# Five x buffers and another order of the first loads in a fused attention and ternary MLP layer

## The diff under test

Five x buffers stand in place of three (32 KB to 56 KB of `regB` become 16 KB to 56 KB). The first three chunk loads of the GpSimd queue wait for tiles 1, 2 and 3 to have landed (before, only the third waited, for tile 2), and the load of tile 4 waits for the fourth chunk. In job list -1 the transposes of tiles 0 and 1 stand ahead of chunks 0 and 1. All copies of chunks 0 and 1 are ScalarE's. For tiles 0 to 3 VectorE makes `x1b` with one tensor_scalar (subtract the mean, multiply by the root), and ScalarE makes only the root, which now has two buffers; tiles 4 to 15 are made by ScalarE as before.

```diff
@@ -46,10 +46,10 @@
     def turn(z, t):
         jobs[z] += [("t", t, 0), ("t", t, 1)]
 
+    turn(-1, 0)
     chunk(-1, 0)
-    turn(-1, 0)
+    turn(-1, 1)
     chunk(-1, 1)
-    turn(-1, 1)
     turn(-1, 2)
     turn(-1, 3)
     for z, c in ((0, 2), (0, 3), (1, 4), (2, 5), (3, 6), (4, 7)):
@@ -74,8 +74,8 @@
 
 
 def on_act(job):
-    kind, _, j = job
-    return kind == "t" or (kind == "w" and j % 2 == 0) or (kind == "o" and j % 2 == 1)
+    kind, c, j = job
+    return kind == "t" or (kind == "w" and c < 2) or (kind == "w" and j % 2 == 0) or (kind == "o" and j % 2 == 1)
 
 
 def evac_count(a, act):
@@ -90,6 +90,7 @@
         RAW.append(job[:2])
 RAW_NO = {c: i for i, c in enumerate(RAW)}
 NRAW = 4
+NX = 5
 
 
 YF = [(0, 0), (0, 1), (0, 2), (1, 0), (0, 3), (1, 1), (1, 2), (1, 3)] + [
@@ -197,7 +198,7 @@
 
         s_const = sem("const_in")
         s_raw = [sem(f"raw_loaded{i}") for i in range(NRAW)]
-        s_x = [sem(f"x_loaded{i}") for i in range(3)]
+        s_x = [sem(f"x_loaded{i}") for i in range(NX)]
         s_bn, s_mv, s_st = sem("x_bnstats"), sem("x_meanvar"), sem("x_negmean")
         s_sln, s_srs, s_snm = sem("x_ln"), sem("x_rstd"), sem("x_nmr")
         s_x1 = sem("x1_made")
@@ -274,7 +275,8 @@
         st_y = [small[:, 32 + 24 * i:56 + 24 * i] for i in range(2)]
         mv_y = small[:, 80:82]
         ln_y = small[:, 82:83]
-        ln_x, rs_x, nr_x = small[:, 170:171], small[:, 171:172], small[:, 172:173]
+        ln_x, nr_x = small[:, 170:171], small[:, 172:173]
+        rs_x = [small[:, 173 + i:174 + i] for i in range(2)]
         st_z, mv_z, nm_z = small[:, 84:108], small[:, 108:110], small[:, 110:111]
         ln_z, rs_z, nr_z = small[:, 111:112], small[:, 112:113], small[:, 113:114]
         r1 = small[:, 116:132]
@@ -291,7 +293,7 @@
         x1T = regA[:, :].bitcast(BF16).rearrange("p (g k t) -> p g k t", g=NG, k=16)
         vals = regB[:, :].bitcast(BF16).rearrange("p (k t) -> p k t", k=16)
         regBb = regB[:, :]
-        xin = [regBb[:, (32 + 8 * i) * KB:(40 + 8 * i) * KB] for i in range(3)]
+        xin = [regBb[:, (16 + 8 * i) * KB:(24 + 8 * i) * KB] for i in range(NX)]
         x1b = [regBb[:, (56 + 4 * i) * KB:(60 + 4 * i) * KB].bitcast(BF16) for i in range(2)]
         wf = [mb(16 * i, 8192).rearrange("p (k c) -> p k c", k=16) for i in range(2)]
         raw = [mb(32 + 4 * i, 2048) for i in range(NRAW)]
@@ -541,15 +543,26 @@
 
         def vector_program(ve):
             def stats_x(t):
-                ve.wait_ge(s_x[t % 3], DMA * (t // 3 + 1))
+                ve.wait_ge(s_x[t % NX], DMA * (t // NX + 1))
                 for i in range(4):
-                    ve.bn_stats(st_x[:, 6 * i:6 * i + 6], xin[t % 3][:, i * T:(i + 1) * T]).then_inc(s_bn, 1)
+                    ve.bn_stats(st_x[:, 6 * i:6 * i + 6], xin[t % NX][:, i * T:(i + 1) * T]).then_inc(s_bn, 1)
                 ve.wait_ge(s_bn, 4 * (t + 1))
-                if t >= 2:
-                    ve.wait_ge(s_snm, t - 1)
+                if 2 <= t < 6:
+                    ve.wait_ge(s_srs, t - 1)
+                    ve.wait_ge(s_x1, t - 1)
+                elif t >= 6:
+                    ve.wait_ge(s_snm, t - 5)
                 ve.bn_aggr(mv_x[t % 2], st_x).then_inc(s_mv, 1)
                 ve.wait_ge(s_mv, t + 1)
                 ve.tensor_scalar(nm_x[t % 2], mv_x[t % 2][:, 0:1], -1.0, None, op0=ALU.mult).then_inc(s_st, 1)
+
+            def x1_first(t):
+
+                ve.wait_ge(s_srs, t + 1)
+                if t >= 2:
+                    ve.wait_ge(s_aux, FILL_NO[("t", t - 2, 1)] + 1)
+                ve.tensor_scalar(x1b[t % 2], xin[t % NX], mv_x[t % 2][:, 0:1], rs_x[t % 2],
+                                 op0=ALU.subtract, op1=ALU.mult).then_inc(s_x1, 1)
 
             def aux_evac(job):
                 if on_act(job):
@@ -619,10 +632,11 @@
 
             ve.memset(carry[:, :], 0.0).then_inc(s_car, 1)
             ve.wait_ge(s_const, 2 * DMA)
-            for job in JOBS[-1]:
-                if job[0] == "t" and job[2] == 0:
-                    stats_x(job[1])
-                aux_evac(job)
+            for t in range(4):
+                stats_x(t)
+                if t:
+                    x1_first(t - 1)
+            x1_first(3)
             for s in range(NS):
                 for tt in range(4):
                     z = 4 * s + tt
@@ -823,17 +837,25 @@
                 ve.tensor_tensor(fx, fx, ff, op=ALU.add).then_inc(s_o, 1)
 
         def scalar_program(se):
+            def x1_root(t):
+                se.wait_ge(s_mv, t + 1)
+                if t:
+                    se.wait_ge(s_srs, t)
+                se.activation(ln_x, mv_x[t % 2][:, 1:2], AF.Ln, bias=eps_ln).then_inc(s_sln, 1)
+                se.wait_ge(s_sln, t + 1)
+                if 2 <= t < 6:
+                    se.wait_ge(s_x1, t - 1)
+                se.activation(rs_x[t % 2], ln_x, AF.Exp, scale=-0.5).then_inc(s_srs, 1)
+
             def x1_make(t):
                 se.wait_ge(s_st, t + 1)
-                se.activation(ln_x, mv_x[t % 2][:, 1:2], AF.Ln, bias=eps_ln).then_inc(s_sln, 1)
-                se.wait_ge(s_sln, t + 1)
-                se.activation(rs_x, ln_x, AF.Exp, scale=-0.5).then_inc(s_srs, 1)
+                x1_root(t)
                 se.wait_ge(s_srs, t + 1)
-                se.activation(nr_x, nm_x[t % 2], AF.Copy, scale=rs_x).then_inc(s_snm, 1)
-                se.wait_ge(s_snm, t + 1)
+                se.activation(nr_x, nm_x[t % 2], AF.Copy, scale=rs_x[t % 2]).then_inc(s_snm, 1)
+                se.wait_ge(s_snm, t - 3)
                 if t >= 2:
                     se.wait_ge(s_aux, FILL_NO[("t", t - 2, 1)] + 1)
-                se.activation(x1b[t % 2], xin[t % 3], AF.Identity, bias=nr_x, scale=rs_x).then_inc(s_x1, 1)
+                se.activation(x1b[t % 2], xin[t % NX], AF.Identity, bias=nr_x, scale=rs_x[t % 2]).then_inc(s_x1, 1)
 
             def aux_evac(job):
                 if not on_act(job):
@@ -878,9 +900,10 @@
                 se.activation(rq, lnf, AF.Exp, scale=-0.5).then_inc(s_rq, 1)
 
             se.wait_ge(s_const, 2 * DMA)
+            x1_root(0)
             for job in JOBS[-1]:
-                if job[0] == "t" and job[2] == 0:
-                    x1_make(job[1])
+                if job[0] == "t" and job[2] == 0 and job[1] < 3:
+                    x1_root(job[1] + 1)
                 aux_evac(job)
             for s in range(NS):
                 for tt in range(4):
@@ -1010,8 +1033,8 @@
 
         def gpsimd_program(gp):
             for r, (kind, c) in enumerate(RAW):
-                if r == 2:
-                    gp.wait_ge(s_x[2], DMA)
+                if r < 3:
+                    gp.wait_ge(s_x[r + 1], DMA)
                 if r >= NRAW:
                     gp.wait_ge(s_aux, FILL_NO[RAW[r - NRAW] + (3,)] + 1)
                 if kind == "w":
@@ -1038,9 +1061,11 @@
 
         def sync_program(sp):
             def x_load(t):
-                if t >= 3:
-                    sp.wait_ge(s_x1, t - 2)
-                sp.dma_start(out=xin[t % 3], in_=x_in[t * P:(t + 1) * P, :]).then_inc(s_x[t % 3], DMA)
+                if t == 4:
+                    sp.wait_ge(s_raw[3], DMA)
+                if t >= NX:
+                    sp.wait_ge(s_x1, t - NX + 1)
+                sp.dma_start(out=xin[t % NX], in_=x_in[t * P:(t + 1) * P, :]).then_inc(s_x[t % NX], DMA)
 
             sp.dma_start(out=tmat[:, :], in_=cmat[:, :]).then_inc(s_const, DMA)
             sp.dma_start(out=tblk[:, :], in_=cblk[:, :]).then_inc(s_const, DMA)
```

## What the kernel has to compute

```python
def _L0_attn_ref(x, W_q, W_kv, W_o):          # H = 16 heads of 128
    q = (x @ W_q.T).reshape(B, S, H, hd)
    kv = (x @ W_kv.T).reshape(B, S, H, hd)
    qf = _l2_normalize_complex(jnp.fft.fft(q, axis=-1))
    kvf = _l2_normalize_complex(jnp.fft.fft(kv, axis=-1))
    kvf = jnp.cumsum(kvf, axis=1)
    values_hat = jnp.fft.ifft(qf * kvf, axis=-1).real
    return values_hat.reshape(B, S, D) @ W_o.T

def _L0_ffn_ref(x, W_fc, W_proj):             # hidden 8192
    h = jnp.einsum('bsd,hd->bsh', x, _ternary_weight(W_fc, 64))
    hn = _rms_norm(jnp.square(jax.nn.relu(h)))
    return jnp.einsum('bsh,dh->bsd', hn, _ternary_weight(W_proj, 64))

x = x + _layernorm(_L0_attn_ref(_layernorm(x), W_q, W_kv, W_o))
x = x + _layernorm(_L0_ffn_ref(_layernorm(x), W_fc, W_proj))
```

## Baseline

| | before |
|---|---|
| time, median of 3 runs | 2744.33 us (2742.98 to 2745.11) |
| profiled execution | 2741.7 us, span of the slowest core 2740.1 us |
| spans of the 8 cores | 2723.5 to 2740.1 us, clock 0.984 to 0.987 |
| TensorE busy | 2602.2 us (95%) |
| VectorE busy | 1904.6 us (70%) |
| ScalarE busy | 1194.4 us (44%) |
| chain that ended last | PE 84%, DMA 6%, DVE 5%, issue 3%, ACT 3% |
| first projection matmul | at 51.75 us |

### Profiler output for the unedited kernel

The page is one execution under the profiler, slowest core; times in us unless marked ns, Lnnn a source line. Parts: engine busy times, 40 slices in busy tenths (PEclk is TensorE's granted clock), DMA queues, the critical chain, the costliest instruction groups (busy, mean ns, idle before and its releaser), DMA issues.

```text
span 2740.1 us, 37246 instructions; the slowest of 8 cores (2723.5 to 2740.1 us)
## 1 busy us (share of the span) xinstructions
PE 2602.2 (95%) x12736; PEld 1218.6 (44%) x12736; DVE 1904.6 (70%) x2177; ACT 1194.4 (44%) x1313; POOL 96.7 (4%) x180
## 2 busy tenths in 40 slices
PE   3889999999989999999999999989999999998988
PEld 2434444444444444444444444434444444443433
DVE  2656666665666677777777777679999987993323
ACT  4764444433444544444554454444544544441000
POOL 0000000000000000000000000000000000000000
PEclk9999999999999999999999999999999999998999
DMA  7513544235544445555554645666676677668996
GB/s 167 131 51 67 96 95 93 45 123 147 148 118 122 68 77 93 81 89 83 84 89 79 91 77 93 106 183 200 185 207 205 202 218 207 194 185 292 305 334 243
DMA packets 133799, 388.48 MB, mean 142 GB/s; under 512 B 7792, under 2 KB 81904, under 8 KB 114672
## 3 DMA queue, kind: packets, MB, share of 16 engines
q1 hardware_dynamic: 106224, 293.82, 36.4%
q0 software_dynamic: 27392, 92.29, 21.6%
HBM read 390.27 MB, written 88.08 MB: 175 GB/s over the span
## 4 chain that ended last, share of the span: by engine, by line
PE 84%; DMA 6%; DVE 5%; issue 3%; ACT 3%; DVEq 0%; ACTq 0%; SPq 0%; POOLq 0%
PE pall L503 32%; PE pall L536 25%; PE pall L432 16%; PE pall L484 7%; DMA regM<-h_scr 5%; DVE regM L790 1%; DVE gs L648 1%; PE pall L391 1%; PE pall L396 1%; ACT regA L847 1%; PE pall L468 1%; PE pall L461 0%; DVE small L546 0%; DMA regM<-wkv 0%; PE pall L517 0%
## 5 line engine op out<-in xcount | busy, mean ns | idle before, releaser
L503 PE MATMUL pall<-regB,regM 128*128 128x512 bf16 x4096 | 894.3, 379 | 0.0
L503 PEld LDWEIGHTS pall<-regB,regM 128*128 128x128 bf16 x4096 | 400.8, 98 | 469.1
L432 PE MATMUL pall<-regA,regM 128*128 128x512 bf16 x2048 | 471.1, 385 | 12.6 <-ACT regA L847 12.5
L536 PE MATMUL pall<-regB,regM 128*128 128x512 bf16 x2048 | 452.5, 383 | 27.7 <-DMA regM<-h_scr 23.2
L648 DVE TENSOR_REDUCE gs<-regM 128x128 f32<-128x2048 bf16 (+1 forms) x128 | 466.0, 3641 | 0.1
L536 PE MATMUL pall<-regA,regM 128*128 128x512 bf16 x2048 | 446.9, 381 | 8.0 <-DMA regM<-h_scr 8.0
L968 ACT ACTIVATE regM<-pall 128x512 bf16<-128x512 f32 x256 | 152.6, 597 | 435.4 <-PE pall L503 432.9
L536 PEld LDWEIGHTS pall<-regB,regM 128*128 128x128 bf16 x2048 | 201.4, 99 | 275.9 <-issue 42.9
L536 PEld LDWEIGHTS pall<-regA,regM 128*128 128x128 bf16 x2048 | 200.8, 98 | 250.2 <-issue 12.9
L432 PEld LDWEIGHTS pall<-regA,regM 128*128 128x128 bf16 x2048 | 195.7, 99 | 253.4 <-issue 41.1
L918 ACT ACTIVATE regM<-regM 128x2048 bf16<-128x2048 bf16 x128 | 244.2, 1908 | 73.0 <-DVE regB L686 23.4
(11 more groups left out here) (90 smaller groups left out, 1776.0 us busy)
## 6 DMA issues: line engine op xcount, KB each, us to landing
regM<-h_scr SPq DMA_DIRECT2D x63, 2048.0 KB, 10.4
regM<-wfc POOLq DMA_DIRECT2D x64, 512.0 KB, 6.3
h_scr<-regM SPq DMA_DIRECT2D x32, 1024.0 KB, 9.4
regM<-wproj POOLq DMA_DIRECT2D x64, 512.0 KB, 7.2
regB<-x_in SPq DMA_DIRECT2D x16, 1024.0 KB, 6.6
regM<-x_in SPq DMA_DIRECT2D x16, 1024.0 KB, 9.4
x_scr<-regM SPq DMA_DIRECT2D x16, 1024.0 KB, 6.3
regA<-x_scr SPq DMA_DIRECT2D x16, 1024.0 KB, 17.8
```

What stands on the lines that cost most here:

```text
L432: h = pe.matmul(bank(tt), wf[p % 2][:, k, tt * P:(tt + 1) * P], x1T[:, g, k, :], start=(k == 0), stop=(k == 15))
L503: h = pe.matmul(bank((n + 4) % 6), tern[m % 3][:, k, :], x3T[:, k, g * T:(g + 1) * T], start=(k == 0), stop=(k == 15))
L536: h = pe.matmul(bank(fbank(v)), h2t[v % 2][:, m, :], wp[q % 2][:, m, :], start=(m == 0), stop=(m == NM - 1))
```

## Forecast, written ahead of the run

The prediction took a chain of latencies in the fill, not TensorE, as the bound. Start 52 - 35 = 17 us earlier, less 1 to 2 given back, leaves about 15.5: 2729 us, range 2720 to 2739.

## Timing with the edit

New time over old: 0.9939, so faster.

The change makes the kernel faster: the ratio of its runs to those of the kernel before is 0.9939, 95% interval 0.992 to 0.9958. Times the median of before, 2744.7 us, that is 16.7 us less (11.5 to 22.0), about 2728 us.

What follows compares the result with a forecast made beforehand.

Steps and rivals of the forecast that it cites:

- the 1.5 us that were to be given back: After the start: x4 to x8 load beside chunks 4 to 7, returning 1 to 2 us of the 17 us gained.
- tile 1's statistics, until 29.00: Fill before the change: tile 1's statistics wait behind VectorE's copies of chunk 1 until 29.00 us; no separate size.
- three costs: Fill before: tile 1's statistics wait until 29.00, tile 3 lands at 37.8, ScalarE's serial work takes 6 to 7 us a tile.
- That TensorE wasn't the bound in the fill: Ahead of the first projection matmul, at 51.75 us, a chain of latencies binds; behind it TensorE is busy nearly throughout.
- Tile 3 lands only at 37.8: Fill before: tile 3 needs a buffer tile 0 frees at 23.9, so lands at 37.8 us; forecast about 22.5 after.
- The normalisation by VectorE, bounded by 2.46 us: VectorE's work in the fill: each normalisation's cost, not in the trace, bounded by the statistics over the same tile, 2.46 us.
- A start at 34 by VectorE's path: First projection: tile 3 in at 22.5, VectorE done at 30.5, transposes and their copies add 3.3, giving 34 us.
- at 36 by ScalarE's queue: First projection: chunk 1's eight 0.55 us copies and tiles 2 and 3's transposes queue on ScalarE; start may be 36 us.
- due at 30.5: Fill after: from tile 3 at 22.5, VectorE's statistics (2.9) and two normalisations (2.46 each, estimated) end at 30.5 us.
- the 35 that the prediction took between its two figures: First projection: forecast start of 35 us, between 34 and 36, against 52 before; 17 us earlier.

## Review

### Why the prediction was right

It forecast 2729 us (2720 to 2739) against about 2728 measured, by moving the first projection matmul from 52 to 35 us. The time and the place of the gain were right. That the number was met within 1 us is in part luck: the start moved 15.9 us and not 17, and the 1.5 us that were to be given back were not.

**The main cause.** The gain is the earlier start of the first projection: 51.35 to 35.45 us in the median of the eight cores, 15.9 of the 16.7 us measured. Its largest single part is the order in VectorE's queue. In the kernel before, VectorE copied half of each weight chunk, in the order of the jobs, and a tile's statistics stood behind those copies: they couldn't start before the chunk had landed and been folded. The prediction named this wait (tile 1's statistics, until 29.00) as one of three costs and gave it no size. Giving only those copies back to VectorE, each chunk's ahead of the next tile's statistics and with all the rest of the change in place, put the start at 44.65, 9.2 us of the 15.9, though the copies take only 2.8 us. On core 4 VectorE idled 6.14 us before the first of them while tile 2 was already in. By the Trainium skill (PSUM — Partial Sum Buffer, Engine vs sequencer instructions), VectorE's and ScalarE's queues are strict first in, first out; the trace agrees, as tile 2, in at 15.95, was first touched at 24.25, right behind the copies. The kernel before with nothing changed but who copies the chunks wasn't run.

**That TensorE wasn't the bound in the fill, and that the gain would be kept: right.** The last projection matmul starts 17.3 us earlier in the median, the slowest core of the profiled executions ends 16.0 us earlier (2740.1 to 2724.1).

**"Tile 3 lands only at 37.8", as one of three costs before: a cost only once the queue is free.** Its landing moved to 21.6 as forecast (22.5). But the five buffers, the new order of loads and of the first jobs together, without the engines' part, put the start at 53.05, 1.7 us later than before: the tiles came early and waited in VectorE's queue. The engines' part without the loads gave 4.35 us, and then VectorE idled 8.69 us for tile 3. Each half hides the other's gain; the prediction, which forecast only both together, didn't say so. The buffers were the smallest part: the whole change with three of them starts at 37.6, 2.15 us later, and its time (ratio 0.993) can't be told from that with five (0.9939).

**The normalisation by VectorE, bounded by 2.46 us: mis-sized.** It took 1.34 us. By the Trainium skill (VectorE: DVE Perf Modes, The perf-mode tier table) an f32 tensor_scalar of 2048 elements out of SBUF takes 1.227 us, in a doubled mode; the 1.34 agrees but for 0.11 us.

**A start at 34 by VectorE's path, or at 36 by ScalarE's queue: the second was it.** The profiled core, the latest of the eight, started at 36.69. The last normalisation was due at 30.5 and ended at 33.3, though two normalisations took 2.2 us less than their bound, because VectorE waited for two roots, 2.03 and 2.96 us, that stood behind the copies of chunks 0 and 1 in ScalarE's queue. The first of these roots could have run from 20.9 us, when its statistics were ready; it ran at 26.77. It is the fault of the kernel before once more, on another engine, and moving the roots ahead of the copies wasn't tried. The other cores waited 3.1 to 4.2 us in all, and their median start is 35.45, near the 35 that the prediction took between its two figures. Letting ScalarE normalise as well put the start at 39.15, 3.7 us later.

**The give-back of 1 to 2 us by loads that share the DMA engines: not there.** A chunk asked for at 44.73 was folded from 60.85, 16.12 us later, exactly the distance of before (60.69 to 76.81), and behind the first projection no engine of this core waited for a DMA up to 620 us. How long these loads took isn't shown by that, only that they came in time.

**Not priced: the order of tiles and chunks.** The prediction counted bytes until all was in. With the first two chunks loaded at once the start was 39.1, 3.65 us later. On core 4 tile 1's statistics began at 18.74 in place of 13.02, and as VectorE needs 4.4 us a tile from there on, those of tile 3 were as late; shorter waits for the roots then made up about half of it on that core.

### What to carry to other kernels

In a start-up chain, write down for each engine what stands in its queue ahead of the work that could already run; an instruction of 0.7 us that waits for a late operand costs all that stands behind it. Keep such instructions on an engine that the chain needs less, or behind the work that is ready, and put the loads in the order in which the slowest step of the chain takes them. Judge the parts of such a change together: loads alone gave -1.7 us here, the engines alone 4.35, both 15.9.

### What was not expected of the hardware

The same bytes (four tiles, two chunks) gave a start 3.65 us apart by order alone. With the chunks held back the first tile's statistics began at 8.93 us on core 4, with two chunk loads beside it at 13.06: what is asked for early and not needed delays what is. By the Trainium skill (DMA: Bandwidth & Descriptors, Issuing engines are not separate DMA queues) transfers started by different engines run on the same 16 DMA engines and interleave; the 4.1 us agree with that.

The first projection accumulation (16 matmuls) took 6.21 us before and 5.30 after on the profiled cores, where the next ones take 3.6. In the kernel after the granted clock fell there: on core 5 it was 1.00 of full speed (2.4 GHz) from 30 us to the start at 36.69, while TensorE was busy for 2.4 of 6.6 us, and 0.50 (1.2 GHz) from 38 to 40. With three x buffers it was 1.00 throughout on three cores, whose first accumulations took 3.40 to 3.61 us, and 0.63 to 0.66 in the mean on the other five, which took 5.3 to 5.5. In the kernel before, six cores show 1.00 and still took 5.6 to 6.3, so whether the clock is all of it stays open.
